# Stack loads with eight rows outermost, and score fills that cover both groups of heads

**Trace summary.** How to read it: one execution, slowest core, us unless ns; L and a number is a source line. 1 busy time by engine, 2 the same in 40 slices (tenths; PEclk the granted TensorE clock), 3 DMA queues, 4 the chain that set the end, 5 groups by cost and what they waited for, 6 DMA issues and landing times. The chain is left out here.

```text
span 4312.4 us, 81260 instructions
## 1 busy us (share of the span) xinstructions
PE 3674.2 (85%) x26151; PEld 2753.3 (64%) x26280; DVE 2671.5 (62%) x7614; ACT 1106.3 (26%) x1820; POOL 2041.8 (47%) x1888
## 2 busy tenths in 40 slices
PE   3748888878887878888787848999999999999998
PEld 2534554545454544454454527899889889989887
DVE  8956666666666756676666734555555555555554
ACT  4722232222232322222232311121212112121211
POOL 1224344343444444444444435555656565665654
PEclk9878787787787878787888868999999999999999
DMA  2532333343333333333334313332333332332320
GB/s 64 130 100 67 79 83 84 75 83 76 84 80 95 73 88 66 94 79 85 80 83 93 77 42 80 69 59 40 82 80 47 73 84 43 55 65 40 79 50 2
DMA packets 287268, 313.80 MB, mean 73 GB/s; under 512 B 99725, under 2 KB 230768, under 8 KB 284832
## 3 DMA queue, kind: packets, MB, share of 16 engines
q1 hardware_dynamic: 201568, 208.08, 20.2%
q0 software_dynamic: 85440, 102.33, 12.5%
HBM read 433.01 MB, written 148.69 MB: 135 GB/s over the span
## 5 line engine op out<-in xcount | busy, mean ns | idle before, releaser
L1560 PE MATMUL ps_y<-wb,hT 128*128 128x256 f32 x6816 | 834.9, 284 | 0.0
L1560 PEld LDWEIGHTS ps_y<-wb,hT 128*128 128x128 f32 x6816 | 822.2, 192 | 0.1
L1545 PE MATMUL ps_h<-xT_f,wa 128*128 128x512 f32 x3408 | 794.9, 393 | 24.7 <-DMA wa<-split_weights,at 22.1
L911 DVE TENSOR_REDUCE nmax<-psm 128x2 f32<-128x512 f32 (+1 forms) x768 | 510.6, 687 | 488.2 <-PE psm L1097 478.9
L1545 PEld LDWEIGHTS ps_h<-xT_f,wa 128*128 128x128 f32 x3408 | 640.8, 190 | 157.7 <-issue 26.7
L1416 ACT ACTIVATE h_raw<-ps_h 128x512 f32<-128x512 f32 x568 | 339.6, 598 | 1372.2 <-PE ps_h L1545 1372.2
L642 ACT ACTIVATE pt<-pse 128x1024 f32<-128x1024 f32 x384 | 388.9, 1023 | 1166.0 <-PE pse L1048 1164.1
L699 POOL TENSOR_TENSOR rstd<-rstd,halfneg 128x2 f32<-128x2 f32 x128 | 91.3, 713 | 1138.5 <-DVE rstd L801 1138.0
L1397 POOL DMA_INDIRECT out_rows<-ys,tok x284 | 490.7, 1728 | 100.4 <-issue 85.9
L1514 DVE TENSOR_SCALAR ys<-ps_y,gate 128x256 f32<-128x256 f32 x284 | 124.4, 479 | 522.5 <-PE ps_y L1560 522.5
L53 DVE TENSOR_TENSOR hT<-h_raw,hT 128x512 fp32r<-128x512 f32 x568 | 393.4, 693 | 19.6
(11 more groups left out here) (197 smaller groups left out, 5282.7 us busy)
## 6 DMA issues: line engine op xcount, KB each, us to landing
split_weights<-wspl SPq DMA_DIRECT2D x64, 512.0 KB, 11.9
split_parts<-split SPq DMA_DIRECT2D x64, 384.0 KB
token_rows<-xa SPq DMA_DIRECT2D x64, 264.0 KB, 2.2
h<-mixed SPq DMA_DIRECT2D x128, 128.0 KB, 2.3
x<-h SPq DMA_DIRECT2D x64, 256.0 KB, 11.0
wraw<-in_wsrc SPq DMA_DIRECT2D x64, 256.0 KB, 11.7
out_rows<-base SPq DMA_DIRECT2D x64, 256.0 KB, 11.8
q_st<-split_parts SPq DMA_DIRECT2D x128, 96.0 KB
```

The lines of the kernel that those rows point to most:

```text
L911: v.tensor_reduce(nmax[:, j, g, s0:s0 + ns], psm[:, k % 2].rearrange("q (s t) -> q s t", s=ns), AX.X, ALU.max, negate=True).then_inc(m_red, 1)
L1545: hmm = mm(ps_h[:, fb % HB], wa[:, a, kc, fb * P:(fb + 1) * P], xT[:, o, kc], start=(kc == k == 0), stop=(kc == KC - 1 and k == 2))
L1560: ymm = mm(ps_y[:, t // 2, t % 2], hT[:, b, a, fb, t * P:(t + 1) * P], wb[:, o, fb], start=(fb == k == 0), stop=(fb == FB - 1 and k == 2))
```

**Timings so far.**

- time, median of 3 runs: 4323.81 us (4312.96 to 4340.12)
- profiled execution: 4314.16 us, span 4312.4 us
- TensorE busy / weight loads: 3674.2 us (85%) / 2753.3 us (64%)
- VectorE, ScalarE, GpSimd busy: 2671.5 (62%), 1106.3 (26%), 2041.8 us (47%)
- transposes of the row maxima, one a step: 64, the first at 319.3 us, the last at 2519.4 us
- waits of TensorE's score line L1043 for the maxima's transfer, 1000 to 2000 us: 115.3 us, 19 times, longest 10.8 us
- reductions of the fills (L911), whole run: 768, mean 687 ns

**Reference program.**

```python
def _L0_attn_ref(x, Wq, bq, Wk, bk, Wv, bv, Wo, bo):   # x = layernorm(h)
    Q, K, V = ...                       # (64, 16 heads, 256, 16)
    Q = _apply_rope(Q, cos, sin)        # odd features become zero: 8 features a head are left
    K = _apply_rope(K, cos, sin)
    scores = einsum('bhqd,bhkd->bhqk', Q, K) * (1.0 / sqrt(hs))
    scores = where(causal, scores, -1e10)
    att = softmax(scores, axis=-1)
    y = einsum('bhqk,bhkd->bhqd', att, V)
    return einsum('bth,oh->bto', y, Wo) + bo
# h = h + attention(layernorm(h)); h = h + experts(layernorm(h))
```

**Modification.** Two edits. The source of each stack load is read with its eight rows outermost and the copies (or parts) inside them, where the copies were outermost; the rows of query and key stacks change their order alike. And a score fill covers both groups of heads: the matmuls of the two groups alternate, each into its own buffer of psm, one reduction covers both buffers, and six fills a step take the place of twelve; psm is then no longer alternated from fill to fill. The calls of the fills in TensorE's and VectorE's order are renumbered.

```diff
-        fills = [(0, 0, 0, 4), (0, 1, 0, 4), (0, 0, 4, 4), (0, 1, 4, 4)] + \
-                [(1, g, s, 2) for s in (0, 2, 4, 6) for g in range(2)]
+        fills = [(0, 0, 4), (0, 4, 4)] + [(1, s, 2) for s in (0, 2, 4, 6)]
...
-                                src = bass.AP(src.tensor, src.offset, [[ahead * P * T, k], *src.ap])
+                                src = bass.AP(src.tensor, src.offset, [src.ap[0], [ahead * P * T, k], *src.ap[1:]])
...
                 def maxima(k):
 
-                    dve.wait_ge(m_pe, 12 * num(i, p) + k + 1)
-                    j, g, s0, ns = fills[k]
-                    v.tensor_reduce(nmax[:, j, g, s0:s0 + ns],
-                                    psm[:, k % 2].rearrange("q (s t) -> q s t", s=ns),
+                    dve.wait_ge(m_pe, 6 * num(i, p) + k + 1)
+                    j, s0, ns = fills[k]
+                    v.tensor_reduce(nmax[:, j, :, s0:s0 + ns],
+                                    psm[:].rearrange("q g (s t) -> q g s t", s=ns),
                                     AX.X, ALU.max, negate=True).then_inc(m_red, 1)
...
-                    if k >= 2 or not first(i, p):
-
-                        pe.wait_ge(m_red, 12 * n + k - 1)
-                    j, g, s0, ns = fills[k]
+                    if k >= 1 or not first(i, p):
+
+                        pe.wait_ge(m_red, 6 * n + k)
+                    j, s0, ns = fills[k]
                     w = 512 // ns
-                    rows = slice(64 * g, 64 * g + KS)
                     for s in range(ns):
-                        mm(psm[:, k % 2, s * w:(s + 1) * w],
-                           q_st[rows, (p + 1) % 4, s0 + s, j * P:(j + 1) * P],
-                           k_st[rows, (p + 1) % 4, s0 + s, 0:w], start=(s == 0), stop=False)
-
-                    mm(psm[:, k % 2].rearrange("q (s t) -> q s t", s=ns)[:, :, w - P:w], identb[:],
-                       mask[:, 0, 0:ns], start=False, stop=True).then_inc(m_pe, 1)
+                        for g in range(2):
+                            rows = slice(64 * g, 64 * g + KS)
+                            mm(psm[:, g, s * w:(s + 1) * w],
+                               q_st[rows, (p + 1) % 4, s0 + s, j * P:(j + 1) * P],
+                               k_st[rows, (p + 1) % 4, s0 + s, 0:w], start=(s == 0), stop=False)
+                    for g in range(2):
+
+                        last = mm(psm[:, g].rearrange("q (s t) -> q s t", s=ns)[:, :, w - P:w], identb[:],
+                                  mask[:, 0, 0:ns], start=False, stop=True)
+                    last.then_inc(m_pe, 1)
...
-                some((0, 1))          # TensorE, and so on through the step
+                some((0,))
...
-                some((10, 11))
+                some((5,))
```

More of the change, by code:

```diff
@@ L849, in choose @@
                     note(v.tensor_reduce(top[:, 1], L2, AX.X, ALU.max))
-                    some((4,))
+                    some((2,))
                     fence()
@@ L853, in choose @@
                     v.tensor_tensor(dif[:], top[:, 1], top[:, 0], ALU.subtract).then_inc(dif_ready, 1)
-                    some((5,))
                     fence()
@@ L929, in some @@
                             maxima(k)
-                some((0, 1, 2, 3))
+                some((0, 1))
                 if s1:
@@ L940, in step @@
                         moments(x0[:, m], 0, var1)
-                    some((4, 5))
+                    some((2,))
                 if s3:
                     divide(0)
-                some((6, 7))
+                some((3,))
                 if s1:
@@ L950, in step @@
                     normalise(xn, x0[:, m], 0, xn_ready)
+                some((4,))
                 if r:
                     locate()
-                some((8, 9))
                 if s3:
                     divide(1)
-                some((10, 11))
+                some((5,))
                 if s3:
@@ L1157, in step @@
                     scores_t(2)
-                some((2, 3))
+                some((1,))
                 if s3:
@@ L1175, in step @@
                     turn_sums(0)
-                some((6, 7))
+                some((3,))
                 if s3:
                     scores_t(5)
+                some((4,))
+                if s3:
                     weigh(1, 0)
@@ L1195, in step @@
                 if s2:
-                    pe.wait_ge(m_red, 12 * num(i, p, 1))
+                    pe.wait_ge(m_red, 6 * num(i, p, 1))
                     nc.tensor.transpose(psm[0:J * NH, 1, 0:P], nmax[:].rearrange("q j g s -> q (j g s)"),
```

**After the run.** New time over old: 0.9359, so faster.

The changed kernel takes 4044.1 us (4037.7 to 4058.1) against 4319.3 us of the kernel before beside it: ratio 0.9359, 95% interval 0.9318 to 0.9400. That is 275 us less, about half of the 540 us that were forecast, and above the range of 3650 to 3980 us.

A forecast was written before the change was run, and what follows sets the result against it. Attention steps were held from outside TensorE, by the maxima's transfers queued behind stack loads. 34.9 us a step less 8.5 is 26.4, times 64 steps about 540 of 4324 us: 3785 us, 8 in 10 between 3650 and 3980.

The forecast's parts named there:

- The stands: Attention stage: row maxima's transfers wait behind stack loads, idling TensorE up to 10.8 us; ending this saves 4.0 us a step.
- the prediction's few engines: Stack loads: DMA engines averaged 0.37 busy, so a few carried the pile; eight rows outermost should spread it over more.
- The clock: TensorE in attention: without stands its clock stays near 0.9, saving some 4 us of 27.5 us work a step at 0.78.
- The reductions off the path: VectorE in attention: its longer, unbuffered reductions are off the path that sets the step; no cost counted.
- The fills' saving: Score fills of both head groups side by side: 163 us or 2.5 us a step less, only 0.5 us counted.
- the loop of SyncE's queue: From one step's maxima through the stack loads to the next maxima: about 27 us, keeping a step from much under 26.
- The way to the other side: Stands remain and TensorE waits 1 us at each of six fills: 384 us less 163, about 4545 us; slower 0.02.

**Why the prediction was right in its direction and wrong in its size.**

The prediction said 3785 us (3650 to 3980): 8.5 us less a step, of which 4.0 us from the end of TensorE's stands for the transfer of the row maxima, 4.0 us from a clock that would then stay near 0.9, and 0.5 us from the fills. Measured were 4044 us and 4.16 us a step.

**The main cause of what was measured.** Both parts of the change count, and they add up. With the new order of the stack loads alone the kernel took 0.9608 of its time, with the six fills alone (each into both score buffers at once) 0.9735, and the product, 0.9353, is the ratio of both (0.9359). The order works mostly on waiting: TensorE's time not busy falls from 5.97 to 3.67 us a step. The fills work on TensorE's busy time: from 28.95 to 25.65 us a step, mostly because the matmuls of the two groups of heads now overlap more. What the change does not get is told in the next points: it trades one wait for another.

In the prediction's own terms the 4.16 us come out, as an estimate, like this. The end of the stands gave 3.0 us of 4.0 (the wait for the maxima's transfer fell from 3.9 to 0.9 us a step). The fills' matmuls gave 2.7 us where 0.5 had been counted (348.0 to 173.2 us busy, over 64 steps). The clock gave some 1.0 us of 4.0 (TensorE's busy time fell by 3.7 us a step in all, 2.7 of them the fills'). The wait for VectorE's reductions cost 2.6 us, where the prediction had put nothing (0.2 to 2.8 us). Together that is 4.1 us. So the 4.3 us a step that are missing from the forecast are the clock's 3.0, the reductions' 2.6 and the stands' 1.0, less 2.2 that the fills gave on top.

**The stands: the mechanism was right, the size too large.** A stand is a stretch in which TensorE stood still until the rows of the maxima had come back from memory. The two small transfers that carry them out and back did stand behind the stack loads. At the end of the stand the engines that move the data were almost all idle (columns: stretch, length, busy by engine with TensorE first, clock, mean busy share of the sixteen DMA engines, GB/s; kernel before):

```profile
1516.00:1518.00 2.00, 0.00 (x0) 0.00 (x0) 0.00 (x0) 0.00 (x0) 1.84 (x3) 0.50 0.13 50
1518.00:1520.00 2.00, 0.00 (x0) 0.00 (x0) 0.00 (x0) 0.00 (x0) 1.92 (x2) 0.50 0.13 50
```

A share of 0.13 is about two engines of sixteen (an estimate, 0.13 x 16); in a stand that was left with the new order alone it was 0.52, about eight. This bears the prediction's few engines out better than the 0.37 that it read: that is the mean of the whole step, and from 1494 to 1511 us, while the loads were being issued, the share was 0.58.

When the rows of the maxima came from a constant, so that TensorE could not wait for them, the old kernel's step fell by 3.9 us, 2.9 of them time not busy. The new order alone took away 2.4 of the 3.9 us a step of this wait (3.9 to 1.5 us). It shortens the way back, but the maxima are also issued closer behind the loads (13.7 us after the first load in the median, 17.7 before), and in one such step the way back still started 9.5 us after the way out and TensorE waited 6.74 us. In the changed kernel 0.9 us of this wait is left, and taking it away altogether there brought no more than 0.7 points (0.9289 against 0.9359, and the two intervals touch).

The Trainium skill, "DMA: Bandwidth & Descriptors", section "Why a DMA increments its semaphore by 16 and not by 1", says that a transfer uses the largest number of engines up to 16 that divides the slowest dimension of both sides, and that a transfer issued as these are takes the lowest-numbered ones. By that rule (an estimate) the loads with several copies went from 3 or 2 engines to 8, not to all 16. The trace agrees with the numbers, about two busy engines in the stand before and about eight with the new order, and with the direction (the 512 KB transfer behind the loads lands in 7.4 us in place of 11.7); no run here shows which engines were used.

**The clock: this step failed most.** The prediction said that TensorE's clock, 0.66 in the step behind a stand and 0.90 in one without, would stay near 0.9 once the stands were gone, worth 4 us a step. In the changed kernel it rose from 0.79 to 0.84 only, with the new order alone to 0.83 (TensorE's busy time fell by 0.6 us a step), and with the transfer's wait removed altogether from the old kernel to 0.85, worth 1.0 us. With that wait removed, the new order and the twelve fills it came to 0.88, near the forecast, and even there the busy time had fallen by only 2.1 us a step (28.95 to 26.84), half of the term. The 27.5 us of work at 0.78 that the term was worked out from stand in no row; the trace has 28.95 us at 0.79.

The clock also falls inside a step without any stand: in the run with constant rows, the new order and twelve fills, TensorE was busy for 1.08 us of the 2 us from 1436 us on, while VectorE was busy for 1.97 us, and the granted clock was down at 0.50 from about 1439 to 1446 us. The 0.90 of the step without a stand (1478.0 to 1510.7 us of the kernel before) already held such a stretch, at its end; it had been read as the clock of an undisturbed step:

```profile
1500.00:1502.00 2.00, 1.10 (x7) 0.71 (x7) 1.97 (x6) 0.00 (x0) 0.58 (x1) 0.87 0.53 45
1502.00:1504.00 2.00, 2.00 (x9) 0.63 (x8) 1.82 (x5) 0.00 (x0) 0.00 (x0) 0.50 0.38 103
...
1508.00:1510.00 2.00, 2.00 (x18) 2.00 (x17) 1.86 (x17) 0.00 (x0) 0.00 (x0) 0.92 0.64 96
```

**The reductions off the path: wrong.** The prediction put VectorE's longer, unbuffered reductions beside the path. TensorE waited 0.2 us a step for the reductions before and 2.8 us after. In one step it stood 1.35 and 1.39 us for two of them, and at the second the clock fell to 0.50. With the transfer's wait taken out of both and the loads in the new order, the kernel with six unbuffered fills was slower than the one with twelve alternating ones, ratio 0.9289 against 0.9080, though its TensorE was busy 1.5 us a step less. So in a kernel without the round trip this half of the change would lose 2.3%. While the round trip is there, it gains 2.65%. The likely reason is that TensorE waits either for the reduction now or for the transfer later, so that part of the new wait costs nothing: with the six fills alone the waits for reductions grew by 2.3 us a step, the waits for the transfer fell by 0.9, and the time not busy grew by only 1.4. That is argued from these numbers, and no run tests it by itself. Nor did a run keep the six fills with buffers that alternate, so how much of the new wait comes from the merged buffers and how much from the longer reductions is open.

The Trainium skill, "TensorEngine Tiling (Array Packing)", Performance Considerations, says that tiling speeds up TensorE but not the emptying of PSUM, which may become the bottleneck. The trace agrees: the fills' matmuls went from 348.0 to 173.2 us busy, and the wait for VectorE in front of them is 182.5 us, though the merged buffers have a part in it that was not separated.

**The fills' saving: counted far too low.** The 2.5 us a step that were estimated from the overlap of the other scores came: the fills' own matmuls were busy 2.7 us a step less, and TensorE in all 3.3 us less with the six fills alone, at a clock of 0.83 in place of 0.79. Only 0.5 us was counted, since the loop of SyncE's queue was held to keep a step from much under 26 us. The rows given for that loop show no 27 us: the two issues of the maxima lie 32.05 us apart. No kernel came near enough for such a floor to matter; the shortest step was 29.49 us.

**The way to the other side** (the stands remain, and TensorE waits 1 us at each of six fills, so that the kernel gets slower) half occurred: with the six fills and the old order of the loads the stands remained, but TensorE waited 2.5 us a step at the fills and not 6, and the kernel was faster still, by 2.65%.

What stays open: the step of 29.49 us that is left with neither the transfer's wait nor unbuffered fills. TensorE is busy 26.84 us of it at a clock of 0.88. How much of the rest belongs to the clock and how much to the chain between TensorE and VectorE was not separated. When the reductions of the changed kernel read only half of the keys, the step became 1.1 us shorter and the clock rose from 0.84 to 0.89, while the wait for the maxima rose from 0.9 to 1.6 us a step, so no single one of these waits holds it.

**What to carry to other kernels.**

A wait that goes need not give its length, as the next one in the loop can move up (with half the reductions one wait fell by 1.0 us a step, the other rose by 0.7, and the step fell by 1.1 us with the help of the clock). A clock that is expected to rise has to be read in short windows of an undisturbed step, not as that step's mean. Two copies of a buffer that are merged to make one engine's work overlap turn into a wait for the reader, whose price depends on what else the writer would have waited for. Where a change has two parts, time each alone: here they multiplied to the whole, and neither the forecast nor the trace of the whole had shown how it divides.

**What the runs showed of the hardware that was not expected.**

- The clock fell without any long stand (kernel with constant rows for the maxima, the new order of the loads and twelve fills): TensorE was busy 1.67, 1.08 and 1.92 of 2 us in three windows in a row, and the granted clock went from 1.00 to 0.50 and stayed there for over 6 us, though TensorE was busy nearly all of that time (1.84, 2.00 and 2.00 of 2 us).
- One reduction over 1024 columns took 1221 ns, two over 512 took 2 x 687: 153 ns less a pair, 59 us of VectorE's time over 384 pairs.
- The maxima's way out and their way back, transfers of 12 KB in one queue: the second started 1.9 us after the first in one step, and 11.2 us after it in the next, where stack loads had been issued closer ahead (16.5 us in place of 18.9). Meanwhile, from 1516 to 1520 us, the sixteen engines were 0.13 busy, at 50 GB/s.
